# The transposed attention contexts: copied out of PSUM by ScalarE and divided by GpSimd, in place of a reciprocal and a product on VectorE

## The chip, the cores and the metric

The kernel runs on one NeuronCore of one Trainium2 chip. The metric is the device time of one execution in microseconds (us); lower is better. Where a number comes from the trace, it comes from one profiled execution, whose engines are named as the profile names them: PE is TensorE's matmul side and PEld its weight load, DVE is VectorE, ACT is ScalarE, POOL is GpSimd, SPq is the DMA queue of SyncE.

## The reference

Two transformer layers in float32. The change lies in the attention of the first one, which is computed over 4 batches of 1024 tokens, 16 heads of 8 columns each, and carries a Gaussian position term `G` in its scores:

```python
scores = jnp.einsum('bhqd,bhkd->bhqk', q, k) / jnp.sqrt(jnp.float32(D))
scores = scores + G
probs = jax.nn.softmax(scores, axis=-1)
ctx = jnp.einsum('bhqk,bhkd->bhqd', probs, v)
ctx = ctx.transpose(0, 2, 1, 3).reshape(ctx.shape[0], key_len, H * D)
return ctx @ wo + bo
```

What follows it (64 routed experts with the best 6 of each token, a linear attention with its feed-forward part, and 8 experts with the best 2) takes the second half of the time and is left as it is.

## The kernel before, in words

`project_batches` makes queries, keys, values and the coefficients of `G` for all batches, and `attend` (from L480) does the attention. Each is a block in which every engine runs its own list of instructions, with semaphores between them, and at whose end all engines meet at a barrier. After `attend` comes `project_and_gate`, whose first instruction on PE transposes rows of `att` (L1018).

In `attend` a batch has 4 groups of 4 heads, a group has 16 steps k, and 8 steps make a half (512 queries). Each step does two things side by side:

- **The softmax and the values of the present group.** `score_step` (L672) makes the transposed scores of two heads for 512 queries, twice in a step (n = 2k and 2k + 1), ACT takes the exponential of each (`probs`, L754, 128x1024), and `values_half` (L691) multiplies them with the values. The values carry a column of ones, so that the sum of the exponentials comes out as ninth column beside the 8 columns of each head. Eight steps add up in one bank, `ctxp`; ACT copies it out as `ctxT` (L744), PE transposes it back to rows of tokens (L647, four 128x128) into a bank of `tp`, and there VectorE takes the reciprocal of the ninth column (L788, 128x16, to `rden`) and multiplies the 8 others by it (L796, to `att`).
- **The row maxima of the next group.** For them PE computes the scores once more with the queries on the partitions (L655, one matmul of 512 columns, kind "X"), and VectorE takes the largest of each row (L802, 128x512). There are four such pairs in a step, 1024 in all. When a group is through, three small instructions (L777 to L779) make a high and a low part of the maxima, PE transposes them (L660, kind "M"), ACT copies them out (`mT`, L739), and SyncE writes them by DMA into the query operands.

"X", "M" and the transposed contexts ("C") share a ring of three PSUM banks, `tp`. Their order is written out by `batch_events` with a place for each event and is the same for all engines: in step k the X lie at k + 0.1, 0.2, 0.6 and 0.7, and the C of half u at 8u + 10.4, so after the first two X of its step. `Ring` counts who fills and who empties. Before PE fills a bank, it waits until the event three places earlier has been emptied (`before`): by `tp_free` where that was an X or a C (both are VectorE's), by `m_copied` where it was an M. Within a step PE's list is: scores 2k, events below k + 0.5, values, scores 2k + 1, events below k + 1, values. In the step of a C two parts of `values_half` stand behind it, because a new half begins.

Over a batch there are 8 C. 29 of the 32 have X events behind them; behind the last three, in the last batch, there are no more maxima to make.

GpSimd does little in this block: it splits the operands of batches 2 and 3 at the start (L369, L370), and adds the bias to the values of the next batch (`build_values`, L415), once in a group from `pool.Fori(1, B)` on.

## Time and profile before

| | |
|---|---|
| time, 3 runs | 1482.0 to 1488.44 us, median 1488.04 |
| the profiled execution | 1487.69 us, of which 1485.7 are its span |
| PE busy | 1256.5 us, 85% of the span |
| VectorE busy | 1071.1 us, 72% |
| ScalarE busy | 784.5 us, 53% |
| GpSimd busy | 353.0 us, 24% |
| mean granted clock of TensorE | 0.877 of full speed |
| attention block | from about 70 to 818 us of the span |

The shares are means over stages that have different limits; in the attention block all of PE, VectorE and ScalarE are above them. A busy time of PE is modelled from the starts of pipelined matmuls, so it does not tell whether PE is at its limit; the distance from one matmul to the next of the same kind does. "Idle before" stands behind an instruction in square brackets, with what ended the idle time; "issue" means that nothing the profile shows was waited for.

### The profile page before, as it was taken

The numbers are of one execution on the slowest core, as the hardware profiler recorded it, in microseconds if no ns is written. First come the engines' busy times: TensorE is split into PE (matmuls) and PEld (weight loads), VectorE is DVE, ScalarE is ACT, GpSimd is POOL, SyncE is SP. The second block draws the span as 40 slices with busy tenths as digits, with TensorE's granted clock in tenths as the row PEclk, the third lists the DMA queues.
The fourth block names the chain that finished last, engine by engine and source line by source line (L and its number), as shares of the span: only waits on it lengthen the run. The fifth ranks groups of instructions, "written<-read, shape, count | busy, mean of one in ns | idle before, by whom it ended". The sixth has DMA issues, their size and how long they took to land. (4 is left out here: it accounts for less than half of the span.)

```text
span 1485.7 us, 28531 instructions
## 1 busy us (share of the span) xinstructions
PE 1256.5 (85%) x9347; PEld 716.3 (48%) x9347; DVE 1071.1 (72%) x2801; ACT 784.5 (53%) x1090; POOL 353.0 (24%) x343
## 2 busy tenths in 40 slices
PE   7599999999998999999999785069389679799993
PEld 4344444444433444444433553058246457687883
DVE  5299999999987999999970697733067665566565
ACT  4306877777765777777778362011044343235441
POOL 5320000000000000000000331475223144767652
PEclk9757999999977999999998897555599989999997
DMA  5661222211222012221100014386350000122244
GB/s 192 253 204 55 84 84 84 84 53 34 84 84 85 19 67 84 84 84 55 56 36 21 29 44 122 109 140 147 140 202 1 0 2 23 53 67 84 69 125 128
DMA packets 75549, 125.18 MB, mean 84 GB/s; under 512 B 11684, under 2 KB 46866, under 8 KB 75339
## 3 DMA queue, kind: packets, MB, share of 16 engines
q1 hardware_dynamic: 68299, 110.28, 21.9%
q0 software_dynamic: 7104, 13.02, 4.1%
q8 instruction: 83, 1.36, 0.4%
q14 instruction: 63, 0.52, 0.1%
HBM read 61.16 MB, written 66.29 MB: 86 GB/s over the span
## 5 line engine op out<-in xcount | busy, mean ns | idle before, releaser
L802 DVE TENSOR_REDUCE mx<-psum 128x1 f32<-128x512 f32 x1024 | 622.0, 681 | 64.2 <-PE psum L655 64.0
L754 ACT ACTIVATE probs<-psum 128x1024 f32<-128x1024 f32 x512 | 519.3, 1025 | 167.5 <-PE psum L672 160.6
L655 PE MATMUL psum<-akT,aqT 32*128 32x512 f32 x1024 | 391.8, 536 | 26.0 <-PEq L63 14.3
L691 PE MATMUL psum<-probs,vaug 128*32 128x256 f32 x4096 | 338.5, 409 | 2.3 <-issue 2.2
L672 PE MATMUL psum<-aqT,akT 32*128 32x512 f32 x1024 | 265.1, 513 | 8.3 <-DMA aqT<-mT 4.0
L655 PEld LDWEIGHTS psum<-akT,aqT 32*128 32x128 f32 x1024 | 184.3, 196 | 81.7 <-DVE mx L802 54.7
L672 PEld LDWEIGHTS psum<-aqT,akT 32*128 32x128 f32 x1024 | 98.9, 189 | 220.8 <-issue 189.6
L691 PEld LDWEIGHTS psum<-probs,vaug 128*32 128x32 f32 x4096 | 86.7, 111 | 132.0 <-ACT probs L754 69.8
L415 POOL TENSOR_TENSOR vaug<-vrows,bv_sb 128x256 f32<-128x256 f32 x16 | 11.5, 729 | 560.0 <-PE psum L691 560.0
L2071 POOL DMA_INDIRECT pair_rows<-yo,dest x78 | 77.5, 993 | 54.2 <-DVE dest L2570 40.5
L2062 POOL DMA_INDIRECT slot_rows<-slotrows,slot x64 | 62.1, 970 | 31.2 <-issue 14.8
L1613 PE MATMUL psum<-yk,ident 128*128 128x512 f32 x96 | 45.4, 625 | 24.4 <-DMA yk<-pick_rows 23.5
L2578 DVE TENSOR_TENSOR hid<-sil,psum 128x256 f32<-128x256 f32 x78 | 32.7, 420 | 40.8 <-ACT sil L2385 38.3
L2385 ACT ACTIVATE sil<-psum 128x256 f32<-128x256 f32 x78 | 29.9, 384 | 57.8 <-PE psum L2266 55.8
L2290 PE MATMUL psum<-down,hidT 128*128 x312 | 52.6, 291 | 0.0
L1390 PE MATMUL psum<-xgT,w1b 128*88 128x64 f32 x256 | 39.6, 356 | 13.7 <-issue 8.7
L932 POOL TENSOR_TENSOR X<-X,bo 128x512 f32<-128x512 f32 x8 | 10.1, 1269 | 165.5 <-POOLq L480 164.8
L1390 PEld LDWEIGHTS psum<-xgT,w1b 128*88 128x88 f32 x256 | 38.1, 266 | 16.9 <-issue 9.1
L1419 ACT ACTIVATE xgT<-psum 128x512 f32<-128x512 f32 x8 | 4.8, 597 | 72.9 <-PE psum L1380 72.9
L1613 PEld LDWEIGHTS psum<-yk,ident 128*128 128x128 f32 x96 | 18.8, 202 | 46.4 <-issue 46.4
L788 DVE RECIPROCAL rden<-psum 128x16 f32<-128x16 f32 x32 | 7.9, 248 | 45.8 <-PE psum L647 45.5
L2290 PEld LDWEIGHTS psum<-down,hidT 128*128 128x128 f32 x312 | 40.7, 190 | 0.3
(306 smaller groups left out, 1826.8 us busy)
## 6 DMA issues: line engine op xcount, KB each, us to landing
slot_rows<-pads SPq DMA_DIRECT2D x32, 585.0 KB
pick_rows<-zeros SPq DMA_DIRECT2D x48, 256.0 KB
yk<-pick_rows SPq DMA_DIRECT2D x8, 1536.0 KB, 7.3
aqT<-query_operands SPq DMA_DIRECT2D x16, 512.0 KB, 4.0
akT<-key_operands SPq DMA_DIRECT2D x16, 512.0 KB, 4.8
xg<-slot_rows SPq DMA_DIRECT2D x78, 65.0 KB
query_operands<-qhi SPq DMA_DIRECT2D x8, 512.0 KB
key_operands<-khi SPq DMA_DIRECT2D x8, 512.0 KB
```

Of the source, the lines that this page charges most:

```text
L655: last = e.matmul(bank[:], qT[u % NG][r, i * P:(i + 1) * P], kT[u % NG][r, c * 512:(c + 1) * 512], start=True, stop=True)
L672: last = e.matmul(scores[:, n % 2, j, :], kT[g][r, kt * P:(kt + 1) * P], qT[g][r, hf * QH:(hf + 1) * QH], start=True, stop=True)
L691: last = e.matmul(ctxp[h * R:(h + 1) * R, q], vaug[g][:, kt, h, :], probs[:, (2 * k + h // 2) % SLOTS, h % 2, q], start=(kt == 0 and part ...
L754: a.activation(probs[:, n % SLOTS, :, :], scores[:, n % 2, :, :], ACT.Exp)\
L802: dve.reduce_max(mx[:, h, i, c:c + 1], bank[:], X_AXIS).then_inc(tp_free, 1)
L1390: last = e.matmul(ps[2 + 2 * a + g % 2][0:I0, x * CAP:(x + 1) * CAP], up_w[:, g % WB5, a, x * I0:(x + 1) * I0], xT[:, g % 2, x * CAP:(x + ...
L1613: last = e.matmul(ps[0][:], t["ident"][:], yk[:, c % YB, :, s * D:(s + 1) * D], start=(s == 0), stop=(s == K0 - 1))
L2062: pool.indirect_dma_start(out=t["slots"], out_offset=bass.IndirectOffsetOnAxis(ap=slot[:, c * CH + k, a:a + 1], axis=0), in_=rows[:, c % R ...
L2071: pool.indirect_dma_start(out=t["ypair"], out_offset=bass.IndirectOffsetOnAxis(ap=dest[:, n % (2 * YB):n % (2 * YB) + 1], axis=0), in_=yo[ ...
L2290: last = e.matmul(bank, hidT[:, n % 2, i * P:(i + 1) * P], w_down[:, bass.ds(expert[n] * F1 + i * D, D)], start=False, stop=(i == 1))
L2385: a.activation(sil[:, n % 2, :], ps[2 + n % 2][:, 0:F1], ACT.Silu).then_inc(sl, 1)
L2578: dve.tensor_tensor(hid[:, n % 2, :], sil[:, n % 2, :], ps[2 + n % 2][:, F1:2 * F1], ALU.mult)\
```

## The change

VectorE no longer touches a C. ACT copies the 9 useful columns of each head out of the bank into SBUF (`crow`, 128x144, two buffers), raising `c_out`, and GpSimd raises the ninth to the power -1 against a constant tile `neg_one` (128x16, to `rden`) and multiplies the others by it (128x128, to `att`), raising `c_own` after each of the two. PE, wherever the bank that it wants last held a C, now waits for `c_out` instead of `tp_free`. The copy's place in ACT's list is behind the exponential of n = 2k + 1 in the step of the C. ACT waits before a copy for GpSimd's work of two halves earlier (`c_own`). GpSimd's loop over batches is now written out, with the two contexts of a group ahead of each `build_values`; the wait until all operands are stored, at the first C, moves from VectorE to GpSimd with the product. Nothing else moves: PE has the same matmuls in the same order.

```diff
--- before.py
+++ after.py
@@ -420,7 +420,8 @@
 
     t["vaug"] = [sb(f"vaug{i}", [P, TB, GH, R]) for i in range(NG)]
     t["zeros"], t["pads"] = sb("zeros", [P, 512]), sb("pads", [P, PAD_ROWS, SLOT])
-    t["cleared"] = [(t["zeros"][:], 0.0), (t["pads"][:, :, 0:SLOT - 1], 0.0),
+    t["neg_one"] = sb("neg_one", [P, 4 * GH])
+    t["cleared"] = [(t["zeros"][:], 0.0), (t["neg_one"][:], -1.0), (t["pads"][:, :, 0:SLOT - 1], 0.0),
                     (t["pads"][:, :, SLOT - 1], float(NOWHERE)), *((v[:], 0.0) for v in t["vaug"])]
     t["kraw"], t["vtok"] = sb("kraw", [P, B * S]), sb("vrows", [P, NT, D])
     t["qhi"], t["khi"] = sb("qhi", [P, 2, S], F32R), sb("khi", [P, 2, S], F32R)
@@ -447,13 +448,13 @@
             self.at = self.filled = self.by_dve = 0
         elif b is None:
             self.at, self.filled = after.at + len(after.events), after.filled + after.count("MXC")
-            self.by_dve = after.by_dve + after.count("XC")
+            self.by_dve = after.by_dve + after.count("X")
         else:
 
             assert len(self.events) % self.BANKS == 0
             self.at = after.at + len(after.events)
             self.filled = (b - 1) * self.count("MXC") + (after.filled + after.count("MXC"))
-            self.by_dve = (b - 1) * self.count("XC") + (after.by_dve + after.count("XC"))
+            self.by_dve = (b - 1) * self.count("X") + (after.by_dve + after.count("X"))
 
     def count(self, kinds, n=None):
         return sum(x[1] in kinds for x in self.events[:n])
@@ -465,7 +466,7 @@
         return self.filled + self.count("MXC", n + 1)
 
     def emptied(self, n):
-        return self.by_dve + self.count("XC", n + 1)
+        return self.by_dve + self.count("X", n + 1)
 
     def before(self, n):
         n -= self.BANKS
@@ -486,7 +487,7 @@
         QH = S // 2
         LEAD = 3
         SLOTS = 8
-        M_STEPS = 3
+        M_STEPS, C_STEPS = 3, 2
         ZERO_FILLS = 48
         qT, kT, loaded = t["aqT"], t["akT"], t["loaded"]
         probs = sb("probs", [P, SLOTS, 2, QH])
@@ -495,15 +496,16 @@
         mT = [sb(f"mT{i}", [GH * 2 * TB, P], F32R) for i in range(2)]
         ctxT = [sb(f"ctxT{i}", [P, QH]) for i in range(2)]
         rden = sb("rden", [P, 2, 4, GH])
+        crow = sb("crow", [P, 2, 4, GH, DH0 + 1])
         att = t["att"]
         vaug, zeros, values_built = t["vaug"], t["zeros"], t["values_built"]
         scores, ctxp, tp = t["scores"], ps[4], [ps[5], ps[6], ps[7]]
         f32 = lambda ap: ap.bitcast(F32)
 
-        (s_ready, p_ready, pv_done, half_copied, tp_full, tp_free, m_copied, m_in, dve_own, dve_c,
-         zeroed) = (sem("p2_" + n) for n in (
+        (s_ready, p_ready, pv_done, half_copied, tp_full, tp_free, m_copied, m_in, dve_own, c_out,
+         c_own, zeroed) = (sem("p2_" + n) for n in (
              "scores_ready", "probs_ready", "pv_done", "half_copied", "tp_full", "tp_free",
-             "maxima_copied", "maxima_in", "dve_steps", "den_ready", "rows_zeroed"))
+             "maxima_copied", "maxima_in", "dve_steps", "context_copied", "context_steps", "rows_zeroed"))
         block = ctx.enter_context(nc.Block())
 
 
@@ -616,11 +618,29 @@
         def _(pool):
             for b in range(2, B):
                 split_operands(pool, t, b)
-            with pool.Fori(1, B) as b:
+
+            def context(b, u):
+
+                s = Steps(pool, c_own, (b * 2 * NG + u) * C_STEPS, alone=True)
+                pool.wait_ge(c_out, b * 2 * NG + u + 1)
+                if (b, u) == (0, 0):
+                    for j in range(B):
+                        stores_done(pool, t, j)
+                tiles = slice(b * TB + u % 2 * CH, b * TB + (u % 2 + 1) * CH)
+                o = att[:, tiles, u // 2 * R:(u // 2 + 1) * R].rearrange("p i (h d) -> p i h d", h=GH)
+                s.do(pool.tensor_tensor(rden[:, u % 2], crow[:, u % 2, :, :, DH0],
+                                        t["neg_one"][:].rearrange("p (i h) -> p i h", h=GH), ALU.pow))
+                s.done(pool.tensor_tensor(o, crow[:, u % 2, :, :, 0:DH0],
+                                          rden[:, u % 2].unsqueeze(3).broadcast_to([P, 4, GH, DH0]), ALU.mult))
+                assert s.n == C_STEPS
+
+            for b in range(B):
                 for u in range(NG):
-
-                    pool.wait_ge(pv_done, (b * NG + u - NG + 1) * STEPS)
-                    build_values(pool, t, bass.ds(b * TB, TB), u)
+                    context(b, 2 * u)
+                    context(b, 2 * u + 1)
+                    if b + 1 < B:
+                        pool.wait_ge(pv_done, (b * NG + u + 1) * STEPS)
+                        build_values(pool, t, slice((b + 1) * TB, (b + 2) * TB), u)
 
         @block.tensor
         def _(e):
@@ -639,6 +659,8 @@
                     _, was, w, half = ring.events[m]
                     if was == "M":
                         e.wait_ge(m_copied, b * NG + w + 1)
+                    elif was == "C":
+                        e.wait_ge(c_out, b * 2 * NG + w + 1)
                     else:
                         e.wait_ge(tp_free, ring.emptied(m))
                 if kind == "C":
@@ -743,9 +765,19 @@
                 a.wait_ge(pv_done, b * BS + 8 * (u + 1))
                 a.activation(ctxT[u % 2][:], ctxp[:], ACT.Copy).then_inc(half_copied, 1)
 
+            def context_rows(b, ring, n):
+
+                u = ring.events[n][2]
+                bank = tp[ring.bank(n)][:].rearrange("p (i h r) -> p i h r", i=4, h=GH)
+                a.wait_ge(tp_full, ring.full(n))
+                if u >= 2 or ring is not batch0:
+                    a.wait_ge(c_own, (b * 2 * NG + u - 1) * C_STEPS)
+                a.activation(crow[:, u % 2], bank[:, :, :, 0:DH0 + 1], ACT.Copy).then_inc(c_out, 1)
+
             def body(b, first, last):
                 ring = ring_of(b, first, last)
                 rows = [n for n, x in enumerate(ring.events) if x[1] == "M"]
+                contexts = [n for n, x in enumerate(ring.events) if x[1] == "C"]
                 for n in range(2 * BS):
                     k = n // 2
                     a.wait_ge(s_ready, b * 2 * BS + n + 1)
@@ -755,10 +787,14 @@
                         .then_inc(p_ready, 1)
                     while rows and ring.events[rows[0]][0] < k + (1 if n % 2 else 0.5):
                         maxima_rows(b, ring, rows.pop(0))
+                    if contexts and n % 2 and ring.events[contexts[0]][0] < k + 1:
+                        context_rows(b, ring, contexts.pop(0))
                     if n % 2 == 0 and k % 8 == 1 and (k > 1 or not first):
                         context(b, k // 8 - 1)
                 if last:
                     context(b, 2 * NG - 1)
+                    context_rows(b, ring, contexts.pop(0))
+                assert not contexts
 
             for n, x in enumerate(first_ring.events):
                 if x[1] == "M":
@@ -782,21 +818,7 @@
             def event(b, ring, n):
                 _, kind, u, at = ring.events[n]
                 bank = tp[ring.bank(n)]
-                if kind == "C":
-                    dve.wait_ge(tp_full, ring.full(n))
-                    v = bank[:].rearrange("p (i h r) -> p i h r", i=4, h=GH)
-                    dve.reciprocal(rden[:, u % 2], v[:, :, :, DH0]).then_inc(dve_c, 1)
-                    dve.wait_ge(dve_c, b * 2 * NG + u + 1)
-                    g, hf = u // 2 % NG, u % 2
-                    if ring is batch0 and u == 0:
-                        for j in range(B):
-                            stores_done(dve, t, j)
-                    tiles = bass.ds(b * TB + (4 * hf if u >= 0 else -4), 4)
-                    o = att[:, tiles, g * R:(g + 1) * R].rearrange("p i (h d) -> p i h d", h=GH)
-                    dve.tensor_tensor(o, v[:, :, :, 0:DH0],
-                                      rden[:, u % 2].unsqueeze(3).broadcast_to([P, 4, GH, DH0]),
-                                      ALU.mult).then_inc(tp_free, 1)
-                elif kind == "X":
+                if kind == "X":
                     dve.wait_ge(tp_full, ring.full(n))
                     h, i, c = at
                     dve.reduce_max(mx[:, h, i, c:c + 1], bank[:], X_AXIS).then_inc(tp_free, 1)
```

**ACT around the first C.** Before, with `ctxT` the copy of the accumulated context and L754 the exponentials:

```order
L754 ACTIVATE probs<-psum 128x1024 x19
L744 ACTIVATE ctxT<-psum 128x512
L754 ACTIVATE probs<-psum 128x1024 x10
L739 ACTIVATE mT<-psum 64x128
L754 ACTIVATE probs<-psum 128x1024 x6
```

Now:

```order
L786 ACTIVATE probs<-psum 128x1024 x19
L766 ACTIVATE ctxT<-psum 128x512
L786 ACTIVATE probs<-psum 128x1024 x3
L775 ACTIVATE crow<-psum 128x144
L786 ACTIVATE probs<-psum 128x1024 x7
L761 ACTIVATE mT<-psum 64x128
L786 ACTIVATE probs<-psum 128x1024 x6
```

The new copy stands three exponentials behind `ctxT`: n = 19, 20 and 21 go first.

**PE from the first C to the next use of its bank, with its waits.** L669 is the transpose of the context (L647 before), L713 the values (L691), L694 the scores (L672), L677 the matmul of the maxima (L655):

```order
L669 MATMUL psum<-ident,ctxT 128x128 [waits p2_half_copied,p2_tp_free]
L669 MATMUL psum<-ident,ctxT 128x128 x3
L713 MATMUL psum<-probs,vaug 32x256 [waits p2_half_copied,p2_probs_ready]
L713 MATMUL psum<-probs,vaug 32x256 x3
L713 MATMUL psum<-probs,vaug 32x256 [waits p2_probs_ready]
L694 MATMUL psum<-aqT,akT 128x512 [waits p2_probs_ready]
L694 MATMUL psum<-aqT,akT 128x512
L677 MATMUL psum<-akT,aqT 128x512 [waits p2_tp_free] x2
...
L677 MATMUL psum<-akT,aqT 128x512 [waits p2_context_copied]
L677 MATMUL psum<-akT,aqT 128x512 [waits p2_tp_free]
```

Before, the list is the same, and both X at its end wait for `tp_free`:

```order
L672 MATMUL psum<-aqT,akT 128x512 [waits p2_probs_ready]
L672 MATMUL psum<-aqT,akT 128x512
L655 MATMUL psum<-akT,aqT 128x512 [waits p2_tp_free] x2
L691 MATMUL psum<-probs,vaug 32x256 [waits p2_probs_ready]
L691 MATMUL psum<-probs,vaug 32x256 x3
```

Only the semaphore of one matmul in 32 has changed: the third X behind a C.

## Rows read from the trace of the kernel before

**Rows 1.** The page: busy tenths and granted clock in 40 slices of 37 us.

```profile
DVE  5299999999987999999970697733067665566565
...
PEclk9757999999977999999998897555599989999997
```

**Rows 2.** Windows of one group each: us; PE, PEld, DVE, ACT, POOL busy; PEclk, DMA, GB/s.

```profile
188.44:230.42 41.98, 40.81 (x400) 17.65 (x396) 40.21 (x72) 33.39 (x35) 0.72 (x1) 1.00 0.20 75
...
401.75:450.61 48.86, 47.48 (x400) 18.76 (x393) 40.96 (x72) 33.59 (x35) 0.73 (x1) 0.79 0.17 64
...
547.89:591.42 43.53, 42.21 (x400) 18.09 (x393) 40.29 (x73) 33.46 (x35) 0.73 (x1) 0.96 0.19 72
```

**Rows 3.** Timeline between two events C: start us, us, engine, line, operation [idle before].

```profile
253.23 19.22 DVE L802 TENSOR_REDUCE mx<-psum 128x1 f32<-128x512 f32 x32 [0.53 <-PE psum L655]
...
259.10 1.02 ACT L754 ACTIVATE probs<-psum 128x1024 f32<-128x1024 f32 x1 [0.17 <-PE psum L672]
```

**Rows 4.** Timeline around one event C, PE, DVE and ACT.

```profile
269.59 0.59 ACT L744 ACTIVATE ctxT<-psum 128x512 f32<-128x512 f32 x1
...
271.31 0.42 PEld L647 LDWEIGHTS psum<-ident,ctxT 128*128 128x128 f32 x4 [0.42 <-DVE mx L802]
...
272.38 0.24 DVE L788 RECIPROCAL rden<-psum 128x16 f32<-128x16 f32 x1
272.65 0.29 DVE L796 TENSOR_TENSOR att<-psum,rden 128x128 f32<-128x128 f32 x1
272.90 0.18 PEld L672 LDWEIGHTS psum<-aqT,akT 32*128 32x128 f32 x2 [0.41 <-issue]
...
272.91 0.50 PE L655 MATMUL psum<-akT,aqT 32*128 32x512 f32 x2
...
273.44 2.03 ACT L754 ACTIVATE probs<-psum 128x1024 f32<-128x1024 f32 x2 [1.43 <-PE psum L672]
273.48 6.07 DVE L802 TENSOR_REDUCE mx<-psum 128x1 f32<-128x512 f32 x10 [0.54 <-PE psum L655]
...
273.92 0.81 PE L655 MATMUL psum<-akT,aqT 32*128 32x512 f32 x2
```

**Rows 5.** Timeline of VectorE behind the first event C.

```profile
146.68 0.29 DVE L796 TENSOR_TENSOR att<-psum,rden 128x128 f32<-128x128 f32 x1
147.51 6.07 DVE L802 TENSOR_REDUCE mx<-psum 128x1 f32<-128x512 f32 x10 [0.54 <-PE psum L655]
```

**Rows 6.** Timeline behind an event C in a stretch of low clock.

```profile
430.88 1.02 ACT L754 ACTIVATE probs<-psum 128x1024 f32<-128x1024 f32 x1 [3.31 <-PE psum L672]
430.92 1.29 DVE L802 TENSOR_REDUCE mx<-psum 128x1 f32<-128x512 f32 x2 [1.94 <-PE psum L655]
...
431.80 0.79 PE L655 MATMUL psum<-akT,aqT 32*128 32x512 f32 x2
```

**Rows 7.** Groups by line and form: operation, shapes, count | busy us, mean ns | idle before.

```profile
L2379 ACT ACTIVATE xh<-psum 128x128 fp32r<-128x128 f32 x78 | 21.6, 277 | 35.4 <-PE psum L2245 35.1 <-issue 0.2
```

**Rows 8.** The same view, POOL: powers (first two) and a product.

```profile
L938 POOL TENSOR_TENSOR mean_rstd<-mean_rstd,neg_half 128x4 f32<-128x4 f32 x8 | 8.2, 1021 | 18.7 <-DVE mean_rstd L1127 18.7
...
L137 POOL TENSOR_TENSOR rstd<-rstd,half 128x8 f32<-128x8 f32 x4 | 6.6, 1645 | 12.7 <-DVE rstd L165 12.6
...
L950 POOL TENSOR_TENSOR xrow<-xrow,gden 128x256 f32<-128x256 f32 x8 | 4.9, 613 | 19.7 <-DVE gden L1151 19.7
```

**Rows 9.** Timeline of the end of the block and the start of the next.

```profile
816.33 0.60 ACT L744 ACTIVATE ctxT<-psum 128x512 f32<-128x512 f32 x1 [1.19 <-PE psum L691]
817.03 0.42 PEld L647 LDWEIGHTS psum<-ident,ctxT 128*128 128x128 f32 x4 [1.26 <-issue]
...
817.73 0.26 DVE L788 RECIPROCAL rden<-psum 128x16 f32<-128x16 f32 x1 [14.44 <-PE psum L647]
818.02 0.29 DVE L796 TENSOR_TENSOR att<-psum,rden 128x128 f32<-128x128 f32 x1
...
818.65 0.63 PE L1018 MATMUL psum<-ident,att 128*128 128x128 f32 x4 [0.95 <-PEq L480]
```

## The prediction

> **What bounds the kernel now.** I began with the busy tenths over the whole span: VectorE stands at 9 in the slices of the attention and PE's clock falls there in only a few slices [rows 1]. So the attention is the place, and VectorE the first suspect. The windows of one group each say how much: in a group of 41.98 us with full clock VectorE is busy 40.21 us, 96%, and ScalarE only 33.39 [rows 2]. The timeline between two events C (the transposed contexts) shows the pace: 32 reductions in 19.22 us without a break, 0.60 us each, so 1.20 us for two, and an exponential of 1.02 us for each two, before which ACT waits 0.17 us for PE [rows 3]. There VectorE sets the pace. ACT has 0.17 us to spare in each half-step, and PE, although it shows as busy, is held back by the ring of three banks.
>
> The question is whether VectorE is also what ends last around a C, since the instructions that go away stand only there. [Rows 4] are that place. PE starts the transposes at 271.31, released by VectorE's reduction of the X three places earlier. Behind them in PE's list stand two parts of the values and the scores of n = 21; those start at 272.90 after an idle time that is "issue", and the first X behind the C starts at 272.91. VectorE has meanwhile reduced its last two X, taken its reciprocal at 272.38 and its product at 272.65, and then sits idle 0.54 us until the new X is there at 273.48. So at a C **VectorE waits for PE, and PE for its own list**. The 0.56 us of reciprocal and product (272.38 to 272.94) lie inside a gap that PE makes.
>
> **What the change removes.** 32 times 0.56 us of VectorE's time, 18 us in all. I cost it at nothing: what hides it is PE's chain from 271.31 to 273.48, which holds no instruction that waits for the product. The bank of the first X behind the C was emptied by a reduction well before 272.38. Without the two instructions VectorE's idle time there should grow from 0.54 to about 1.1 us, and its next reduction start where it did.
>
> **What it adds on ACT, and to whom that matters.** Only the third X behind a C wants C's bank. Before, it started at 273.92 and could have started earlier as far as this bank goes (free at 272.94) [rows 4]. Now it waits for ACT's copy, and the copy stands behind the exponential of n = 21. That exponential cannot start before 273.44, since its scores are PE's at 272.90. Step by step:
> - The copy starts before the exponential has fully ended: `ctxT` started 0.10 us before the end of its predecessor in the same list, so 273.44 + 1.02 - 0.10 = 274.36.
> - Its own duration isn't in the trace. Nearest rows: a copy of 128x128 out of PSUM takes 0.277 us [rows 7], one of 128x512 0.59 [rows 4]. That is 0.8 ns an element, and 144 elements make 0.29 us. Bounds 0.26 and 0.59, should the pattern of 9 out of 32 columns be slow; I take 0.29, as 128x128 is so near. End: 274.65.
> - From an end on ACT to a start on PE: `ctxT` ends at 816.93, its transpose's weight load starts at 817.03 [rows 9]: 0.10. The third X starts at 274.75 in place of 273.92, 0.83 later.
> - From the start of an X to its reduction: 272.91 to 273.48, 0.57. So the third reduction starts at 275.32. It used to start at 273.48 + 2 x 0.60 = 274.68. **VectorE loses 0.64 us.**
>
> Behind the late X in PE's list stand the values, the scores of n = 23 and the next X. These come with the same delay and just ahead of VectorE's need (275.75 + 0.57 = 276.3 against 276.5), so nothing is lost twice; nor is anything won back, since from there on VectorE runs at its pace without a pause. ACT's next exponential is pushed by 0.2 us, and the one after it had to wait for PE anyhow. Bounds for an event: 0.2 us, if the copy were as short as 0.26 and the hand-over took nothing and PE caught up a half-step, and 0.95 us with the copy of 0.59.
>
> 24 of the 29 C with X behind them lie in stretches of full clock, with gaps like this one (the first of all has the same 0.54 us [rows 5]). 24 x 0.64 = 15.4 us. The other 5 have the low clock; at one of them the exponential starts at 430.88 and the third X at 431.80 [rows 6]. 430.88 + 0.92 + 0.29 + 0.10 = 432.19, which is 0.40 us later, on PE, which paces this stretch: 5 x 0.40 = 2.0 us. Two of the last three C have no X behind them, and the copy costs at most itself, part of it in ACT's idle time: 0.2 us.
>
> **The end of the block.** After the last C everything is serial. Before: the reciprocal at 817.73, the product to 818.31, and the next block's transpose at 818.65, through the barrier [rows 9]. Now: copy 0.29, hand-over 0.05, then GpSimd. A power there takes 1.02 us for 4 elements a partition and 1.65 for 8 [rows 8], 0.156 us an element and 0.4 ahead of it; for 16 elements 2.9 us. The product has 0.61 us at 256 elements [rows 8]; for 128 I take 0.4 (bounds 0.3 and 0.7), and 0.15 for the wait between the two. Together 3.8 against 0.58: +3.2 us.
> The Trainium skill ("GPSIMD Engine Reference", Elementwise — side-by-side cycle accounting) gives for a GpSimd tensor_tensor 4497 ns at 2048 elements, some 2.2 ns an element, and keeps to "use DVE for elementwise" at a ratio of about 2. By that figure the power would cost a few tenths and the end +0.6 us; the rows of this kernel's own powers speak against it by far, and the sum goes by them.
>
> **GpSimd's queue.** A context costs it 3.4 us, two of them and one `build_values` come in 42 us, so ACT's wait for the work of two halves earlier is met long before. Its wait for the stored operands at the first C costs nothing: VectorE had the same wait, and its product there started 0.03 us after the reciprocal [rows 5]. SyncE's list is as it was.
>
> **The clock.** PE gets one more idle spot of some 0.4 us behind each C, and groups that the program makes alike kept their clock or lost it before [rows 2], so the margin is thin. A group with one short fall took 43.53 us instead of 41.98, one with long low clock (mean 0.79) 48.86 [rows 2]: 1.5 us and 6.9 us more. I take two further short falls: +3 us, as an estimate; nothing excludes a shift the other way, so the bounds are -3 and +20.
>
> **Sum.** 15.4 + 2.0 + 0.2 + 3.2 + 3 = +23.8 us on the profiled execution's 1487.7 us (its span of 1485.7 and 2 us around it; the median of the runs is 1488.0, so either base serves): **1511 us**, slower by 1.6%. About 0.5%, 7.4 us, is what a measurement of this kernel can tell from no change.
>
> **The rivals.**
> - *VectorE's time counts after all: faster.* The argument for it is its 96%. If the X behind a C were released by VectorE and not by PE's list, 29 x 0.56 = 16.2 us would go and 3.4 come: 1475 us. It decides from the point where PE has the next X ready before VectorE is done with the product. Against it stand the "issue" before 272.90 and VectorE's idle 0.54 us behind the product. Chance 0.06.
> - *The late copy is absorbed: no change.* If PE runs ahead by more than I read, or starts its part before the C sooner once VectorE is relieved, the delay of an event falls to 0.1 us or less, and the end with some 3 us is left: 1491 us. For it: PE's slack per half-step, hidden in the modelled busy time. Against it: PE needs the released bank at a fixed place of its list, with three banks only. Chance 0.12.
> - *The clock falls often: slower by more.* If the added idle spots tip six to eight more windows and bring one long spell, 7 x 1.5 + 6.9 = 17 us come on top of 1511: 1528 us. For it: groups with the same instructions had mean clocks of 1.00, 0.96 and 0.79 [rows 2]. Against it: the added idle spot is no longer than those that the group of 41.98 us already has, and it kept its clock. Chance 0.20.
> The Trainium skill ("TensorE: Matmul & The Clock Gate", A second HAM failure mode: psum-queue depth-cycling) says that PE idling shortly and often, while it cycles through PSUM banks, makes the clock swing between its two levels. The low-clock windows here agree in kind, and by that rule this rival would be the likelier one.
>
> That the change doesn't do what it says I leave out: the order of each engine's instructions shows copy, power and product where the diff puts them.
>
> **How the numbers follow.** The forecast (delay of 0.3 to 0.95 us an event, 1500 to 1522 us) has 0.62; with the clock's 0.20 that makes slower 0.82. No change has 0.12, faster 0.06. The range takes in both bounds of the copy and most of the clock's case: from 1494 to 1532 us, leaving out the faster case, half of the unchanged one and a long series of clock losses.
>
> **What would show it.** Right: behind a C VectorE idles about 1.1 us before the first reduction; two reductions later it idles again, some 0.6 us, put down to PE, which in turn waited for ACT's copy; a full-clock group takes 43.3 us instead of 42.0; the copy takes 0.29 us, the power 2.9, and from the start of the last `ctxT` to the next block's first transpose it is about 5.5 us instead of 2.3. Wrong: VectorE's second idle spot is missing, or the full-clock group stays at 42.0 or falls; then the step "PE cannot have the third X earlier" failed. If the groups grow by more than 2 us each, it is the clock or a longer copy, and the granted clock by window tells which.

## The result, and the profile after

The changed kernel takes 1506.72 us, the median of 4 runs (1498.86 to 1512.69), beside 1488.24 for the kernel before in the same session (4 runs, 1482.0 to 1494.96): ratio 1.0127, 95% interval 1.0073 to 1.0181. (Every ratio here is one of fast runs: executions more than 1.5% above the fastest of their kernel count in the medians, and not in the ratio.) That is 18.5 us slower where 23.8 were forecast. The prediction of 1511 us (1494 to 1532, slower 0.82) was right, and its steps can be read one by one.

| | before | after |
|---|---|---|
| profiled execution's own time | 1487.69 us | 1498.86 us |
| its span, mean granted clock | 1485.7 us, 0.877 | 1496.7 us, 0.880 |
| a full-clock group, from one `rowmax` to the next | 41.98 us | 43.13 us |
| last `ctxT` to the next block's first transpose | 2.32 us | 5.58 us |
| that transpose starts at | 818.65 us | 834.17 us |
| the rest of the span | 667.0 us | 662.5 us |

The block of the attention is 15.5 us longer between these two profiled executions. The rest, which the change does not touch, is 4.5 us shorter: in the routed experts the stretch of low clock lasts 157 us in the changed kernel's execution and 164 in the other. That is the clock that each execution was granted there; the instructions are the same.

The page of the changed kernel, busy time, tenths, clock and two of its groups (out<-in, shapes, count | busy us, mean ns | idle ahead of it, and what ended it):

```profile
PE 1262.9 (84%) x9347; PEld 717.5 (48%) x9347; DVE 1058.0 (71%) x2737; ACT 787.3 (53%) x1122; POOL 458.8 (31%) x408
...
DVE  5298899989987889889880487933157665666565
...
PEclk9756999999997999999999899555599989989997
...
L824 DVE TENSOR_REDUCE mx<-psum 128x1 f32<-128x512 f32 x1024 | 624.5, 682 | 92.2 <-PE psum L677 92.0
...
L631 POOL TENSOR_TENSOR rden<-crow,neg_one 128x16 f32<-128x16 f32 x32 | 93.0, 2907 | 630.1 <-ACT crow L775 630.1
```

VectorE's 9s of [rows 1] have become 8s and 9s. It does less and waits longer: 92.2 us ahead of its reductions, put down to PE, where it was 64.2 before:

```profile
L802 DVE TENSOR_REDUCE mx<-psum 128x1 f32<-128x512 f32 x1024 | 622.0, 681 | 64.2 <-PE psum L655 64.0
```

"Put down to PE" does not say what PE waited for; for that one goes to a single event.

The timeline of the changed kernel around a C (start us, us, engine, line, operation [idle before <- what ended it]), which answers to [rows 4]:

```profile
279.73 0.50 PE L677 MATMUL psum<-akT,aqT 32*128 32x512 f32 x2
...
280.27 1.02 ACT L786 ACTIVATE probs<-psum 128x1024 f32<-128x1024 f32 x1 [1.44 <-PE psum L694]
280.31 1.29 DVE L824 TENSOR_REDUCE mx<-psum 128x1 f32<-128x512 f32 x2 [1.03 <-PE psum L677]
281.19 0.28 ACT L775 ACTIVATE crow<-psum 128x144 f32<-128x144 f32 x1
281.36 1.03 ACT L786 ACTIVATE probs<-psum 128x1024 f32<-128x1024 f32 x1
...
281.53 0.18 PEld L677 LDWEIGHTS psum<-akT,aqT 32*128 32x128 f32 x2 [0.61 <-ACT crow L775]
281.53 0.50 PE L677 MATMUL psum<-akT,aqT 32*128 32x512 f32 x2 [0.30 <-ACT crow L775]
281.55 2.91 POOL L631 TENSOR_TENSOR rden<-crow,neg_one 128x16 f32<-128x16 f32 x1 [16.67 <-ACT crow L775]
282.06 4.28 DVE L824 TENSOR_REDUCE mx<-psum 128x1 f32<-128x512 f32 x7 [0.47 <-PE psum L677]
...
284.61 0.41 POOL L633 TENSOR_TENSOR att<-crow,rden 128x128 f32<-128x128 f32 x1
```

Read it from the first X behind the C (279.73). Its reduction starts 0.58 us later, after 1.03 us of idle time on VectorE: before, 0.54 us of idle time stood there behind the product, and the missing product has only lengthened it. Two reductions later VectorE idles again, 0.47 us. The X that it wants was started at 281.53, and what ended PE's wait there is ACT's `crow`. That copy stands at 281.19, behind the exponential of 280.27, as its place in ACT's list says. Without the wait the third reduction would have started at 280.31 + 2 x 0.60 = 281.51; it starts at 282.06. One event costs 0.55 us. The two idle spots together are 0.49 + 0.47 us more than before; at 29 events that is 27.8 us, and the page has 92.2 - 64.2 = 28.0. The second spot stands behind all 29 C, with 0.46 or 0.47 us each.

Windows of one full-clock group of the changed kernel (us; PE, PEld, DVE, ACT, POOL busy; PEclk, DMA, GB/s):

```profile
243.85:286.98 43.13, 41.38 (x397) 17.64 (x395) 39.48 (x68) 33.58 (x38) 7.32 (x5) 1.00 0.19 72
```

Beside 41.98 us [rows 2]: 1.15 us more for two C, that is 0.58 each. (Full-clock groups of later batches are longer in both kernels, up to 42.5 us before; so groups are compared at the same place of the block, and the three pairs with full clock differ by 1.12 to 1.17 us.) Of the 29 C with an X behind them, 28 have a weight load of PE that `crow` released; it is not a matter of some groups.

The end of the block, changed kernel, which answers to [rows 9]:

```profile
828.59 0.60 ACT L766 ACTIVATE ctxT<-psum 128x512 f32<-128x512 f32 x1 [1.19 <-PE psum L713]
...
830.00 0.29 ACT L775 ACTIVATE crow<-psum 128x144 f32<-128x144 f32 x1 [0.81 <-PE psum L669]
830.36 2.90 POOL L631 TENSOR_TENSOR rden<-crow,neg_one 128x16 f32<-128x16 f32 x1 [9.23 <-ACT crow L775]
833.41 0.41 POOL L633 TENSOR_TENSOR att<-crow,rden 128x128 f32<-128x128 f32 x1
...
834.17 1.09 PE L1040 MATMUL psum<-ident,att 128*128 128x128 f32 x4 [4.21 <-PEq L481]
```

5.58 us from the start of `ctxT` to the transpose, 3.26 more than before. PE has been idle for 4.21 us by then, and its first four transposes take 1.09 us instead of 0.63: the clock has gone to its lower level meanwhile.

**A scale for the clock.** In the experiments the unchanged kernel ran 89 times beside the others: median 1484.3 us, from 1470.9 to 1517.2, at mean granted clocks of 0.887 down to 0.846. A straight line through these (1487.2 us at 0.872, and 1.04 us longer for each 0.001 less) leaves 1.5 us of scatter, and the four sessions, taken alone, lie on it within 0.6 us of each other. So most of what moves a run is the clock that it was granted, and two kernels with nearly the same mean clock are best compared at the same clock. What a kernel does to its own clock is taken out by that. "At equal clock" below means each run shifted along this line to 0.872. The changed kernel's 4 runs come to 1507.3 so, 20 us above the line. Of before's runs ahead of the experiments only the profiled one has a clock on record (1487.69 us at 0.877); it lies 5.6 us above the same line. So the change costs between 14 and 20 us.

### The profile page after: what moved, and what is told of

Read it like the earlier page. It is cut to its first block and busy times, and to the rows that moved or that the text cites. A ratio compares the mean times of both kernels' runs of the same rounds, so it can differ in the third digit from the quotient of the medians.

```text
span 1496.7 us, 28548 instructions
## 1 busy us (share of the span) xinstructions
PE 1262.9 (84%) x9347; PEld 717.5 (48%) x9347; DVE 1058.0 (71%) x2737; ACT 787.3 (53%) x1122; POOL 458.8 (31%) x408
## 5 line engine op out<-in xcount | busy, mean ns | idle before, releaser
L824 DVE TENSOR_REDUCE mx<-psum 128x1 f32<-128x512 f32 x1024 | 624.5, 682 | 92.2 <-PE psum L677 92.0
L677 PE MATMUL psum<-akT,aqT 32*128 32x512 f32 x1024 | 385.6, 536 | 33.5 <-PEq L63 13.9
L713 PE MATMUL psum<-probs,vaug 128*32 128x256 f32 x4096 | 337.5, 408 | 1.2 <-issue 1.1
L631 POOL TENSOR_TENSOR rden<-crow,neg_one 128x16 f32<-128x16 f32 x32 | 93.0, 2907 | 630.1 <-ACT crow L775 630.1
L694 PE MATMUL psum<-aqT,akT 32*128 32x512 f32 x1024 | 265.2, 513 | 7.8 <-issue 3.9
L677 PEld LDWEIGHTS psum<-akT,aqT 32*128 32x128 f32 x1024 | 180.4, 195 | 95.3 <-DVE mx L824 54.2
L694 PEld LDWEIGHTS psum<-aqT,akT 32*128 32x128 f32 x1024 | 98.7, 189 | 220.1 <-issue 177.6
L713 PEld LDWEIGHTS psum<-probs,vaug 128*32 128x32 f32 x4096 | 86.4, 110 | 130.7 <-issue 65.4
L2312 PEld LDWEIGHTS psum<-down,hidT 128*128 128x128 f32 x312 | 40.7, 190 | 0.0
L1635 PEld LDWEIGHTS psum<-yk,ident 128*128 128x128 f32 x96 | 18.5, 199 | 45.6 <-issue 45.5
L2401 ACT ACTIVATE xh<-psum 128x128 fp32r<-128x128 f32 x78 | 21.6, 277 | 35.4 <-PE psum L2267 35.4
L2285 PE MATMUL psum<-brow,one 128*128 x78 | 38.0, 487 | 0.8 <-DVE xl L2587 0.8
```

The costliest lines, as they stand in the source:

```text
L631: s.do(pool.tensor_tensor(rden[:, u % 2], crow[:, u % 2, :, :, DH0], t["neg_one"][:].rearrange("p (i h) -> p i h", h=GH), ALU.pow))
L677: last = e.matmul(bank[:], qT[u % NG][r, i * P:(i + 1) * P], kT[u % NG][r, c * 512:(c + 1) * 512], start=True, stop=True)
L694: last = e.matmul(scores[:, n % 2, j, :], kT[g][r, kt * P:(kt + 1) * P], qT[g][r, hf * QH:(hf + 1) * QH], start=True, stop=True)
L713: last = e.matmul(ctxp[h * R:(h + 1) * R, q], vaug[g][:, kt, h, :], probs[:, (2 * k + h // 2) % SLOTS, h % 2, q], start=(kt == 0 and part ...
L824: dve.reduce_max(mx[:, h, i, c:c + 1], bank[:], X_AXIS).then_inc(tp_free, 1)
L1635: last = e.matmul(ps[0][:], t["ident"][:], yk[:, c % YB, :, s * D:(s + 1) * D], start=(s == 0), stop=(s == K0 - 1))
```

## The experiments

My theory was: the loss is (A) the place of ACT's copy in its list, which makes the third X late, 29 times, and (B) the serial division at the end of the block; and the relief of VectorE is worth nothing since PE's list ends last at a C. The rivals: ACT's added work or the hand-over over three engines costs wherever it stands; VectorE's freed 0.56 us do count and hide a larger loss; the clock makes the difference.

### The copy one exponential earlier (a1_copy_early)

```diff
-                    if contexts and n % 2 and ring.events[contexts[0]][0] < k + 1:
+                    if contexts and n % 2 == 0 and ring.events[contexts[0]][0] < k + 0.5:
```

> The changed kernel with ScalarE's copy of the context one exponential earlier, behind n = 2k instead of n = 2k + 1, so that it lies in ScalarE's 1.4 us of idle time. If the copy's place in ScalarE's list is what costs (my theory), VectorE's second idle spot behind a C (0.47 us) is gone, a full-clock group takes 42.0 us again, and only the end of the block (+3.2 us) is left: 1491 us. If the copy and its hand-over cost wherever they stand, or GpSimd's work beside the reductions does, the second spot stays and the time is 1503 to 1510 us. If VectorE's freed time counts as soon as the copy is out of the way, a group takes 41.4 us or less and the time is below 1482 us.

Measured: 1491.38 us (10 runs), ratio 1.0062 (1.0014 to 1.011); at equal clock 2.9 us above before. A full-clock group, and VectorE between two C (windows, then timeline):

```profile
194.65:236.61 41.96, 40.83 (x397) 17.63 (x395) 39.29 (x67) 33.98 (x38) 7.32 (x5) 1.00 0.20 74
```
```profile
210.26 19.23 DVE L824 TENSOR_REDUCE mx<-psum 128x1 f32<-128x512 f32 x32 [1.02 <-PE psum L677]
```

Behind 1.02 us of idle time VectorE runs 32 reductions without a break, and the group is back at 41.96. The same copy, the same 0.28 us, the same power and product on GpSimd: all of A was the place in the list. What is left at equal clock, 2.9 us, is of the size of the end of the block, which this kernel still has.

### The last context on VectorE (a2_last_on_vector)

The changed kernel; only the very last context is again divided by VectorE out of the bank.

```diff
                     context(b, 2 * NG - 1)
-                    context_rows(b, ring, contexts.pop(0))
+                    contexts.pop(0)
...
+                if last:
+                    n = len(ring.events) - 1
+                    dve.wait_ge(tp_full, ring.full(n))
+                    v = tp[ring.bank(n)][:].rearrange("p (i h r) -> p i h r", i=4, h=GH)
+                    dve.reciprocal(rlast[:], v[:, :, :, DH0]).then_inc(last_own, 1)
+                    dve.wait_ge(last_own, 1)
```

> The changed kernel, but the very last context of the block divided by VectorE straight out of the bank, as before. My theory: from the start of the last ctxT copy to the next block's first transpose it takes 2.3 us as before instead of 5.5, and nothing else changes (groups of 43.1 us at full clock). Rival: the barrier waits for GpSimd's last but one context anyhow, and 5 us stay.

Measured: one run of 1510.87 us at a clock of 0.867, at equal clock 1505.7; a single run cannot show 3 us in the total. The groups stay at 43.13. The end of its block:

```profile
843.77 0.60 ACT L768 ACTIVATE ctxT<-psum 128x512 f32<-128x512 f32 x1 [1.19 <-PE psum L715]
...
845.18 0.26 DVE L838 RECIPROCAL rlast<-psum 128x16 f32<-128x16 f32 x1 [42.82 <-PE psum L671]
845.47 0.29 DVE L841 TENSOR_TENSOR att<-psum,rlast 128x128 f32<-128x128 f32 x1
...
846.08 0.63 PE L1051 MATMUL psum<-ident,att 128*128 128x128 f32 x4 [0.93 <-PEq L481]
```

From `ctxT` to the transpose 2.31 us, as before (2.32), and the transposes take 0.63 us again. B is the serial copy, power and product, 3.3 us; by the place of the work alone it comes and goes.

### No division at all, and the division twice (b1_no_division, b2_division_twice)

Is VectorE's time at a C worth anything? Both start from the kernel before. The first leaves the division out, so its contexts are never written; the second does it a second time into buffers that nobody reads.

```diff
-                    dve.reciprocal(rden[:, u % 2], v[:, :, :, DH0]).then_inc(dve_c, 1)
...
-                    dve.tensor_tensor(o, v[:, :, :, 0:DH0],
-                                      rden[:, u % 2].unsqueeze(3).broadcast_to([P, 4, GH, DH0]),
-                                      ALU.mult).then_inc(tp_free, 1)
+                    if ring is not batch0 or u >= 2:
+                        dve.wait_ge(tp_free, ring.emptied(n) - 2)
+                    dve.tensor_copy(rden[:, u % 2], v[:, :, :, DH0]).then_inc(tp_free, 1)
```

> The kernel before, in which VectorE does neither the reciprocal nor the product: it copies the ninth columns (128x16) and frees the bank with that, so the contexts are not written. If VectorE's time at a C is hidden by PE's list (my theory), its idle time behind a C grows from 0.54 to about 0.85 us, a full-clock group stays at 42.0 us, and the time at 1488 us. If VectorE's time counts, 0.35 us for each of 29 C go: a group of 41.3 us and 1478 us.

```diff
+                    dve.reciprocal(rden2[:, u % 2], v[:, :, :, DH0])
+                    dve.tensor_tensor(o2[:], v[:, :, :, 0:DH0],
+                                      rden[:, u % 2].unsqueeze(3).broadcast_to([P, 4, GH, DH0]),
+                                      ALU.mult)
```

> The kernel before with reciprocal and product each done a second time on VectorE into buffers that nobody reads. VectorE's 0.54 us of idle time behind a C should swallow the added 0.56 us: by my theory the idle time goes to zero, a full-clock group takes 42.0 to 42.2 us and the time is 1488 to 1491 us. If VectorE's time counts, 29 x 0.56 = 16 us come: 1504 us, and a group takes 43.1 us.

Measured: without the division 1494.88 us (10 runs), ratio 1.0056 (1.0022 to 1.009); with it twice 1488.22 (10 runs), ratio 1.0021 (0.9982 to 1.0061). At equal clock both stand 0.4 us above before. A group and the place at a C, first without, then twice:

```profile
241.17:283.18 42.01, 40.85 (x397) 17.64 (x395) 39.46 (x69) 33.38 (x36) 0.73 (x1) 1.00 0.20 74
```
```profile
275.97 0.17 DVE L790 COPY rden<-psum 128x16 f32<-128x16 f32 x1
...
277.08 6.07 DVE L794 TENSOR_REDUCE mx<-psum 128x1 f32<-128x512 f32 x10 [0.94 <-PE psum L655]
```
```profile
203.16:245.12 41.96, 40.84 (x397) 17.63 (x394) 40.81 (x75) 33.38 (x36) 0.73 (x1) 1.00 0.20 75
```
```profile
281.49 0.25 DVE L789 RECIPROCAL rden<-psum 128x16 f32<-128x16 f32 x1
...
282.60 6.07 DVE L807 TENSOR_REDUCE mx<-psum 128x1 f32<-128x512 f32 x10 [0.23 <-PE psum L656]
```

VectorE's share of the group goes from 39.46 to 40.81 us, and the group stays at 42.0. Its idle time gives way, 0.94 against 0.23 us (0.54 with one division), and that is all. The second division overlaps the first in part, so it added 0.31 us and not 0.56; a point at which VectorE would start to count was not reached in this pair. The first kernel's mean time lies 7.9 us above that of the runs beside it (the medians are 11.9 us apart), and its mean clock, 0.866 against 0.873, accounts for 7.8 of them on the line. Why its runs had the lower clock stays open; what follows the block works on other values there, since the contexts are not written.

### Both mends together (c0_early_last)

The edits of the first two experiments in one kernel: nothing of the division is left on VectorE but the last one.

> The changed kernel with both mends: the copy behind n = 2k and the last context divided by VectorE. By my theory nothing of the loss is left and nothing is gained either, since PE's list hides VectorE's 0.56 us: full-clock groups of 42.0 us and the time of the kernel before within 0.2%. Rival: VectorE's 18 us begin to count once copy and end cost nothing: 1470 us.

Measured: 1487.96 us (10 runs), ratio 0.9998 (0.9953 to 1.0044), at equal clock no difference. VectorE between two C:

```profile
220.24 15.04 DVE L826 TENSOR_REDUCE mx<-psum 128x1 f32<-128x512 f32 x25 [1.03 <-PE psum L679]
```

A and B make up the whole loss. And the idea of the change in its best form, with 31 of 32 divisions taken from VectorE and no cost elsewhere, brings nothing at this place of C: VectorE idles 1.03 us where it used to divide. It is so in every group that this kernel and before both have at full clock, and not only in the one shown: the five pairs of groups differ by 0.04 us at most.

### The copy one exponential later (d1_copy_later, d2_copy_later_again)

If the place decides, one exponential later must cost one more.

```diff
-                    if contexts and n % 2 and ring.events[contexts[0]][0] < k + 1:
+                    if contexts and n % 2 == 0 and ring.events[contexts[0]][0] < k:
```

> The changed kernel with ScalarE's copy one exponential later still, behind n = 2k + 2. If the third X behind a C waits for the copy's place in ScalarE's list (my theory), an exponential more is in the way: the copy ends about 1.0 us later, VectorE's second idle spot grows from 0.47 to about 1.5 us, a full-clock group takes 45.1 us instead of 43.1, and the time is some 29 us above the changed kernel's: 1525 to 1540 us. If the delay came from anything else (the copy's length, GpSimd), groups stay at 43.1 us.

Measured: one run, 1657.34 us at a mean clock of 0.758. The timeline behind a C:

```profile
253.75 1.29 DVE L824 TENSOR_REDUCE mx<-psum 128x1 f32<-128x512 f32 x2 [1.02 <-PE psum L677]
...
255.65 0.28 ACT L775 ACTIVATE crow<-psum 128x144 f32<-128x144 f32 x1
255.98 0.50 PE L677 MATMUL psum<-akT,aqT 32*128 32x512 f32 x2 [1.30 <-ACT crow L775]
...
256.52 0.69 DVE L824 TENSOR_REDUCE mx<-psum 128x1 f32<-128x512 f32 x1 [1.47 <-PE psum L677]
```

The idle time of VectorE two reductions behind the C is 1.47 us instead of 0.47, as the place says. But the sum of that is some 30 us beyond the changed kernel, and 150 came. The page's clock row and the window of most of the block, which ends at 992.8 us here:

```profile
PEclk9655886577957557676776797965559989989997
```
```profile
60.00:870.00 810.00, 750.15 (x5374) 271.19 (x5378) 598.05 (x984) 457.25 (x500) 107.74 (x72) 0.68 0.18 66
```

The mean clock is 0.68 in this window and 0.69 up to the block's end, where the block of the changed kernel had 0.91. I ran the same kernel again to see whether this was one bad execution:

> The kernel of d1 again, for its clock. Its one run lay at a granted clock of 0.758 and took 1657 us where the idle spots alone give about 1536 us. If the low clock belongs to this order of work, every run is at 0.78 or below and above 1600 us; if it was one unlucky run, the runs spread from 1530 us at a clock of 0.87.

Measured: 1609.86 and 1610.64 us at 0.799 and 0.803, ratio 1.084 (1.0762 to 1.0918). So it belongs to this order of work. The block's mean clock is 0.76 in the profiled one of these. PE idles 1.29 or 1.30 us for the copy behind all 29 C, in both profiles, instead of 0.24 to 0.30, and the clock falls in most slices of the block. Shifted to 0.872 along the line, which is an estimate far outside the 0.846 to 0.887 that the line was drawn from, the three runs come to 1535 to 1539 us: some 30 us above the changed kernel's 1507, which is what the wait alone was priced at. The rest goes with the clock. It is the rival of the prediction, in a kernel one exponential further on. What I expected of the first of these runs was wrong in size, 30 us against 103 to 150, because it priced the wait and not the clock, which fell with it. Only these two lengths of the idle spot were tried, 0.30 and 1.30 us, so where between them the clock begins to fall is open.

### Another place for C itself (c1, c2, e1, e2)

If PE's list ends last at a C because its transposes stand in a full place of it, then moving them should shorten the group, and only then could VectorE's freed time count. The place is one number, `8 * u + 10.4` in `context_turned`, counted in steps k of the list; 12.4 is two steps later (four half-steps, and not the two of which one expectation below speaks). Two places were tried, each with VectorE's division (from the kernel before) and with ACT and GpSimd (from the kernel with both mends).

```diff
-            return [(8 * u + 10.4, "C", u, None)]
+            return [(8 * u + 12.4, "C", u, None)]
```

> The kernel before (VectorE divides) with the event C two steps later, at 8u + 12.4, so that PE's transposes no longer stand just ahead of the doubled values of a new half. VectorE's idle spot behind a C should then shrink, as PE has caught up by four half-steps, but VectorE's 0.56 us of division, hidden until now, should come out: one idle spot of some 0.5 us at the doubled values and 0.56 us of work at the C, so a full-clock group of 42.0 to 42.3 us, as before. Rival: PE's whole chain just moves along and VectorE idles as long as before at the new place: 42.9 us or more.

> The same move of C to 8u + 12.4 in the changed kernel with both mends. Here VectorE has no division to do at the C, and PE's transposes (0.6 us) should fit into what PE is ahead: a full-clock group of 41.0 us instead of 42.0, 15 groups, so some 15 us below the kernel before: ratio 0.990. If PE isn't ahead by 0.6 us four half-steps later, the group stays at 42.0 us and the ratio at 1.00.

Measured: with VectorE 1472.11 us (6 runs), ratio 0.992 (0.989 to 0.995); with ACT and GpSimd 1481.0 (12 runs), ratio 0.9964 (0.9932 to 0.9995). The second missed its 0.990, and its group of 41.0 us; the group of the first came out below the 42.0 to 42.3 expected. A group of each, and VectorE around a C, first with VectorE's division:

```profile
196.92:238.76 41.84, 40.69 (x397) 17.33 (x394) 40.38 (x71) 33.40 (x36) 0.72 (x1) 1.00 0.20 75
```
```profile
216.59 0.25 DVE L788 RECIPROCAL rden<-psum 128x16 f32<-128x16 f32 x1
216.87 0.29 DVE L796 TENSOR_TENSOR att<-psum,rden 128x128 f32<-128x128 f32 x1
217.26 14.44 DVE L802 TENSOR_REDUCE mx<-psum 128x1 f32<-128x512 f32 x24
```
```profile
194.18:236.04 41.86, 40.68 (x397) 17.35 (x394) 39.48 (x68) 33.85 (x38) 7.32 (x6) 1.00 0.20 75
```
```profile
214.54 14.44 DVE L826 TENSOR_REDUCE mx<-psum 128x1 f32<-128x512 f32 x24 [0.59 <-PE psum L679]
```

Here VectorE goes from the product into 24 reductions without idle time: the division fills the gap exactly. Without the division the gap is there, 0.59 us, and the group is as long (41.86 beside 41.84). In six of the eight groups that both have at full clock they differ by 0.07 us at most; in the other two the kernel with ACT and GpSimd is 0.3 us shorter (42.17 beside 42.51 and 42.22 beside 42.53). So at this place VectorE's freed time brings little, and VectorE stands at the edge of counting.

The other place, just ahead of a pair of X:

```diff
-            return [(8 * u + 10.4, "C", u, None)]
+            return [(8 * u + 12.05, "C", u, None)]
```

> The kernel before (VectorE divides) with the event C at 8u + 12.05, directly ahead of the pair of X of its half-step, so that no values and scores stand between the transposes and the next X. Theory: at a C three banks leave VectorE 1.14 us of work, and PE now needs 0.59 + 0.57 = 1.16 us until the next X is ready, so VectorE no longer idles there and its division counts in full: a full-clock group of 41.8 us (0.27 us idle at the doubled values and 0.56 us of division, twice), about the kernel of c1. Rival (PE's chain is not the limit): no difference from 8u + 10.4, 42.0 us.

> The same place 8u + 12.05 in the changed kernel with both mends. Theory: with PE's chain to the next X cut to 1.16 us against VectorE's 1.14, VectorE idles next to nothing at a C and has no division to do, so that its freed 0.56 us count for the first time: a full-clock group of 40.7 us, 15 groups, 19 us below the kernel before, ratio 0.987, and some 1.1 us a group below e1. If ScalarE's copy is late for the third X again, a second idle spot shows two reductions on and the group stays near 41.5 us. If the freed time never counts, it equals e1.

Measured: 1489.21 us with VectorE (12 runs), ratio 1.0041 (1.0005 to 1.0078), 1479.97 with ACT and GpSimd (12 runs), ratio 0.9971 (0.9937 to 1.0005). Both forecasts of the group missed (41.8 and 40.7 us were expected):

```profile
199.08:241.49 42.41, 41.45 (x397) 17.64 (x395) 40.37 (x72) 33.38 (x36) 0.72 (x1) 1.00 0.20 74
```
```profile
195.27:237.53 42.26, 41.30 (x397) 17.63 (x394) 39.46 (x67) 33.74 (x38) 7.32 (x6) 1.00 0.20 74
```
```profile
214.64 15.63 DVE L826 TENSOR_REDUCE mx<-psum 128x1 f32<-128x512 f32 x26 [0.80 <-PE psum L679]
```

The last row tells why they missed. I had put VectorE's work in hand, when PE starts its transposes, at 1.14 us for every place. Here PE starts them at 213.52 and VectorE's last reduction ends at 213.84; the next X starts at 214.10 and VectorE resumes at 214.64. With three banks PE is never more than about two X ahead, and here it was less, so the time of the transposes on PE shows as idle time on VectorE.

At this place VectorE's division does count. A group of a later batch and VectorE in it, first with VectorE's division, then without:

```profile
327.54:370.56 43.02, 41.75 (x397) 17.90 (x393) 40.37 (x71) 33.41 (x36) 0.73 (x1) 1.00 0.20 73
```
```profile
346.76 0.26 DVE L788 RECIPROCAL rden<-psum 128x16 f32<-128x16 f32 x1 [0.38 <-PE psum L647]
347.19 0.29 DVE L796 TENSOR_TENSOR att<-psum,rden 128x128 f32 x1 [0.17 <-DVE rden L788]
347.40 15.63 DVE L802 TENSOR_REDUCE mx<-psum 128x1 f32<-128x512 f32 x26
```
```profile
322.39:365.06 42.67, 41.37 (x398) 17.89 (x393) 39.47 (x67) 33.78 (x38) 7.29 (x6) 1.00 0.19 74
```
```profile
342.08 15.64 DVE L826 TENSOR_REDUCE mx<-psum 128x1 f32<-128x512 f32 x26 [0.80 <-PE psum L679]
```

VectorE waits 0.38 us for the transposes, divides, and goes on reducing at once. PE had started the next X at 346.65, and an X takes 0.53 to 0.58 us from its start to its reduction, so it was ready by 347.23; VectorE takes it at 347.40. What ends last before the next reduction is the product, and not the next X. From the end of the last reduction to the start of the next it is 1.03 us with the division and 0.80 without (0.89 and 0.80 in the first pair of windows). Of the six groups that both kernels have at full clock, the one without VectorE's division is shorter in all, by 0.05 to 0.35 us. At 29 C, 0.09 to 0.23 us each make 3 to 7 us, and at equal clock the two kernels are 5.7 us apart (12 runs each in one session, mean clocks 0.876 and 0.875, 1.4 to 1.6 us of scatter in a single run). This is the condition that the prediction gave for its first rival: PE has the next X ready before VectorE is done with the product. At 10.4, where the changed kernel has its C, it does not hold. It pays for nothing here either, since both kernels at 12.05 are above before at equal clock, by 7.5 and 1.8 us.

Groups and totals agree only roughly: from its groups the first should be 16 x 0.4 = 6.4 us above before (7.5 measured at equal clock), the second 4.5 above (1.8 measured), and the kernel with ACT and GpSimd at 12.4 should be 2 below (4.1 measured).

I ran the first of these four, 12.4 with VectorE's division, a second time, since its groups account for 16 x 0.15 = 2.4 us and not 12:

> The kernel before with the transposes of a context two half-steps later in PE's list (8 * u + 12.4), a second time, since its gain of 0.8% came from 6 runs and its groups are only 0.15 us shorter (16 x 0.15 = 2.4 us). If the gain is of the order of work: median 1470 to 1475 us beside 1483 to 1485 of before, ratio about 0.992, and a mean clock above before's again. If most of it was the luck of those runs' clocks: about 1480 us, ratio 0.997 to 0.999, as the groups alone say. Full-clock groups 41.84 us under both.

Measured: a median of 1490.96 us (12 runs), above the 1488.6 of before in that session; ratio 0.9965 (0.9914 to 1.0016). One stray execution took 4008.91 us; the other 11 lie between 1465.17 and 1501.43, their clocks between 0.890 and 0.857. At equal clock they are 2.0 us below before, and the first 6 runs were 5.0 below. So a gain of 2 to 5 us is what can be said for this place, as far as the clock line carries; the rest of the 0.8% of the first session was the clocks that it drew, and the times of the second session alone show no gain.

## Why the prediction was right, step by step

- **What bounds a C.** "At a C VectorE waits for PE, and PE for its own list": right. Idle time in front of the first reduction 1.03 us (forecast about 1.1). No division, one, and a second one added leave the group at 42.0. "I cost it at nothing" was right, and the rival that VectorE's time counts has fallen for this place of C. Its condition is real: with C at 12.05 PE has the next X ready before the product is done, and there the division costs VectorE 0.09 to 0.23 us at a C.
- **The copy.** It takes 0.285 us in the mean (forecast 0.29, bounds 0.26 and 0.59). The strided 9 of 32 columns cost nothing extra.
- **The third X.** VectorE loses 0.55 us in the timeline and 0.58 by the group, where 0.64 were forecast; a group of 43.13 instead of 43.3. Its parts: ACT's copy started 0.92 us after its exponential, as forecast, and the X started 0.06 us after the copy's end, in place of 0.10. From the X to its reduction it was 0.53 us instead of 0.57. This term was mis-sized a little: 0.06 to 0.09 us too much, 24 times, some 2 us. The 0.40 us for the five C at low clock were worked out by another path, PE's. In the changed kernel four C stand in low stretches (VectorE waits 2.5 to 2.8 us there before its first reduction), and the second idle spot is 0.46 or 0.47 us as elsewhere; nothing speaks for a price of its own there.
- **The rival of an absorbed copy** needed 0.1 us an event or less. It has fallen too; 28 of 29 events show PE waiting for the copy.
- **The end of the block.** 3.26 us, forecast 3.2. Power 2.90 us (2.9), product 0.41 (0.4). The Trainium skill ("GPSIMD Engine Reference", Elementwise — side-by-side cycle accounting) has its figure for an addition, and it does not carry over to the power, which took 2.91 us for 16 elements a partition. For the product, 0.41 us at 128 elements, an estimate from that page's figure, 128 x 2.2 ns = 0.28 us without any fixed time, comes near.
- **The clock.** +3 us was an estimate, and its size can't be told from these runs: 0.003 of mean clock, which any two executions differ by, makes 3 us. The changed kernel's four runs have a mean clock of 0.873, and before's in the four sessions of the experiments 0.871 to 0.876, so no loss shows. In the profiled executions 5 of 15 groups have a clock of 0.96 where 3 had it before, but before had a group at 0.79 where the changed kernel has 0.96, and the longest low spell of both falls in the group after that (0.84 and 0.81); one execution of each can't settle that. No run shows the 3 us, and the forecast did not need them: without this term the sum is 20.8 us, beside 18.5 measured and 14 to 20 at equal clock.
- **The rival of a falling clock** (1528 us, 0.20) was not what happened, but its mechanism is real and close by: with the copy one exponential later the kernel takes 1610 to 1657 us. The Trainium skill ("TensorE: Matmul & The Clock Gate", A second HAM failure mode: psum-queue depth-cycling) names the mechanism; the runs agree with it for PE's idle spots of 1.30 us, with which the block's mean clock is 0.68 and 0.76, and not for those of 0.30, with which it is 0.91 as before.

## What to carry to other kernels

An engine at 96% of its time may still have idle spots exactly where the work stands that one wants to take from it; look at what ends its wait there before moving anything, for the freed time only lengthens that wait. That can turn within a fraction of a microsecond: with the same work not quite two steps later in PE's list, just ahead of a pair of X, VectorE's division was on the path by 0.09 to 0.23 us. A bank of a ring is given back by whoever reads it last, and a copy that is short in itself costs what stands ahead of it in its engine's list: here 0.3 us of copy cost 0.55 us behind an exponential and nothing one exponential earlier. And a difference of medians of half a per cent between two kernels on this chip says little until the granted clocks beside the times have been compared.

## What the runs showed of the hardware

- A longer wait of PE cost far more than its length. 0.30 us of idle time behind each C left the block's mean clock where it was; 1.30 us at the same place went with a mean clock of the block of 0.68 and 0.76 instead of 0.91, and took the kernel from 1507 to between 1610 and 1657 us, with the same instructions. I had expected 30 us.
- The time of the unchanged kernel follows its mean granted clock by 1.04 us for 0.001, over 89 runs from 0.846 to 0.887, with 1.5 us left over. The clock accounts for nearly all of the 46 us between the fastest and the slowest.
- A power on GpSimd took 2.91 us for 16 elements a partition, 182 ns an element, where its product took 0.41 us for 128.
- Still open: why the kernel without the division drew clocks of 0.866 in the mean over ten runs, with groups and idle spots like the others.
